# Messages and gates of a two-layer graph network: three products of rounded parts, or one product of plain fp32

## The chip, the cores and the metric

The kernel runs on one core of a Trainium2 chip. The metric is the time of one execution on the device, in microseconds (us). TensorE multiplies matrices, VectorE (DVE in the rows), ScalarE (ACT) and GpSimd (POOL) work element by element, and transfers are issued from SyncE (SP) and from GpSimd. PE in a row is TensorE multiplying, PEld is TensorE loading the stationary operand.

## The reference, cut to what matters

There are 3125 nodes with 256 features and 50000 edges, sorted by destination. The first layer is a typed attention over the edges; its output goes through a typed linear map `Wa`, a residual and a layer norm, and gives `x1`. The second layer multiplies every node by one of 16 relation matrices and weighs the result by a gate:

```python
all_msg = jnp.einsum('nf,rfo->rno', h, weight)        # 16 matrices of 256 x 256
msg = all_msg[rel_type, src] * norm
all_gate = jnp.einsum('nf,rf->rn', h, gate_weight[..., 0])
gate = jax.nn.sigmoid(all_gate[rel_type, src])[:, None]
msg = msg * gate
agg = jax.ops.segment_sum(msg, dst, num_segments=n_nodes)
return jax.nn.relu(agg)
```

Here `h` is `x1`. A second residual and layer norm follow. Everything is float32.

## The kernel before, in words

The nodes are cut into 26 tiles of 121. Three stages follow one another.

The first stage builds tables in memory: for every node its query, and for each of five edge types its key and value (`kv_table`). Seven steps of up to four tiles do it; each step ends when its stores have landed. Just before the last steps GpSimd also issues the loads of the 16 relation matrices (L594, two transfers of 2 MB) into `wr`, which is a view of the second half of the gather buffer `kv`.

The second stage has 26 rounds (`l0`), one a tile, each over the 2048 edges that end in the tile. In a round GpSimd gathers the edges' rows of `kv_table` (L607, 16 gathers), TensorE hands each edge its query by a product with a one-hot matrix (`hand_queries`, L760), VectorE multiplies and reduces to scores, a softmax runs over the sorted edges by scans (whose carry between partitions goes through TensorE: `turn_carry` L810, ScalarE's `keep_carry`, two scans, `turn_back` L816), and TensorE sums the weighted values (`aggregate`, L825, plain fp32). The rounds are a software pipeline: round r also normalises the tile of round r-1, multiplies it by `Wa` (`project`, L778, plain fp32), makes its `x1` and its gates (L794), and makes the messages of the tile of round r-2. Messages are made in 8 chunks of two relations (`message`, L802); ScalarE scales each chunk by the gate as it copies it out (`keep_message`, L1053), and SyncE stores two chunks at a time to the message table (L468). The order on every engine is written out by hand in `l0`: on TensorE, chunks 2 and 3 stand between `turn_carry` and `turn_back`, the other six between other steps. Rounds 0 and 1 have no messages yet; behind the last round the two last tiles' 16 chunks follow.

The third stage waits until all messages are stored. GpSimd then gathers message rows (L623, 416 gathers), and TensorE sums them for each tile (L914, plain fp32).

A message chunk before is a product in the format `float32r` of high and low parts. `x1T_r` and `wr_r` hold the rounded value (written by ScalarE) and what the rounding left (written by VectorE's `low_part`, L1195); `PASSES` multiplies high by high, high by low and low by high. So a chunk is 2 halves of the features x 3 = 6 matmuls with 512 columns. Gates are 6 matmuls of 16 columns. ScalarE and VectorE split the relation matrices into `wr_r` once, between the first stage and round 0 (L1109 and L1195), and GpSimd's gathers into the second half of `kv` wait for that (`wr_low`, L604).

Of the kernel before, what the change touches and what calls it, by code (L numbers as in the profile page):

```python
# [151 lines left out]
def build(nc, x, nt_rows, rec, dst_lines, norm, dst_grid, Wk, Wq, Wv, Ratt, Rmsg, pri, Wa, skip, Wr, gate_w, out):  # L152
# [11 lines left out]
    with ctx:  # L164
# [31 lines left out]
        gw = sb("gw", [P, HALVES, RT])  # L196
        gw_r = sb("gw_r", [P, 2, HALVES, RT], F32R)
        eps = sb("eps", [P, 1])
# [41 lines left out]
        with ExitStack() as l_life:  # L240
            def lsb(name, shape, dt=F32):
                return sb(name, shape, dt, l_life)
            xb = lsb("xb", [NODES, 2, C])
            x1 = lsb("x1", [NODES, 2, C])
            z = lsb("z", [NODES, C])
            kv = lsb("kv", [P, 2, U, ROW])
            with ExitStack() as m_life:
                def msb(name, shape, dt=F32):
                    return sb(name, shape, dt, m_life)
                wr_r = msb("wr_r", [P, 2, HALVES, RT, C], F32R)  # L250
                mstage = msb("mstage", [NODES, 2, RT // PARTS, C])
# [12 lines left out]
                hm = msb("hm", [NODES, NT, C])  # L264
                hmT = msb("hmT", [P, HALVES, NT, NODES])
                x1T_r = msb("x1T_r", [P, 2, 2, HALVES, NODES], F32R)
            onehot_w = lsb("onehot_w", [P, LB, U, NODES])
            mrows = kv[:, :, :, :].rearrange("p b u c -> p (b u c)")[:, 0:LB * U * C].rearrange(
                "p (b u c) -> p b u c", b=LB, u=U)


        wr = kv[:, 1, :, :].rearrange("p u c -> p (u c)")[:, 0:HALVES * RT * C].rearrange(
            "p (h r c) -> p h r c", h=HALVES, r=RT)

# [23 lines left out]
        ld_x0, ld_w, w_high, w_low = sem("ld_x0"), sems("ld_w", 3), sem("w_high"), sem("w_low")  # L298
        rel_high, rel_low, wr_high, wr_low, gw_high, gw_low = (sem(n) for n in (
            "rel_high", "rel_low", "wr_high", "wr_low", "gw_high", "gw_low"))  # L300
        const_ready, zeroed, rel_ready, ident_high = (sem(n) for n in (
# [26 lines left out]
            "wa_done", "xs_ready", "z_ready", "st_ready", "mv_ready", "sd_ready", "rstd_ready", "x1_ready"))  # L328
        x1T_filled, x1T_high, x1T_low, gate_psum, eg_ready, eg1_ready, gate_ready = (sem(n) for n in (
            "x1T_filled", "x1T_high", "x1T_low", "gate_psum", "eg_ready", "eg1_ready", "gate_ready"))  # L330
        m_filled, m_evac = sems("m_filled", 2), sems("m_evac", 2)
# [88 lines left out]
        def _(sp):  # L420
# [57 lines left out]
            load(Round(sp, 0, 0))  # L478
            sp.dma_start(wa[:, :, :, :], Wa.rearrange("t (h p) n -> p t h n", p=P)).then_inc(ld_wa, 16)
            rounds(sp, l0)  # L480
            store_messages(Round(sp, LAST, 0))
# [18 lines left out]
            with general(sp):  # L500
# [36 lines left out]
                for h in range(HALVES):  # L537
                    sp.dma_start(wr[:, h, :, :], Wr[:, h * P:(h + 1) * P, :].rearrange("r p n -> p r n")).then_inc(ld_wa, 16)

# [23 lines left out]
        def _(pool):  # L563
# [27 lines left out]

            pool.wait_ge(xm_ready, STEPS)
            for h in range(HALVES):
                pool.dma_start(wr[:, h, :, :], Wr[:, h * P:(h + 1) * P, :].rearrange("r p n -> p r n")).then_inc(ld_wr, 16)  # L594
            pool.wait_ge(tables_over, 1)
# [3 lines left out]
            def gather(pair):  # L599

                for par in range(2):
                    settle(pool, const_ready)
                    if isinstance(pair, int) and par == 1:
                        pool.wait_ge(wr_low, HALVES)  # L604
                    pool.wait_ge(idx_ready[par], pair)
# [50 lines left out]
        def _(pe):  # L656
# [78 lines left out]
            pe.wait_ge(tables_over, 1)  # L735
            pe.wait_ge(gw_high, 1)
            pe.wait_ge(gw_low, 1)

# [50 lines left out]
            def gates(f):  # L789
                pe.wait_ge(x1T_high, f.done)  # L790
                pe.wait_ge(x1T_low, f.done)
                terms = [(h, a, c) for h in range(HALVES) for a, c in PASSES]
                for n, (h, a, c) in enumerate(terms):
                    last = mm(b_gate, x1T_r[:, f.par, a, h, :], gw_r[:, c, h, :],  # L794
                              start=(n == 0), stop=(n == len(terms) - 1))
                last.then_inc(gate_psum, 1)

            def message(f, c):
                pe.wait_ge(m_evac[c % 2], f.nth(MB, c // 2 + MB))
                terms = [(h, a, w) for h in range(HALVES) for a, w in PASSES]  # L800
# [29 lines left out]
            def l0(r):  # L830
# [90 lines left out]
            with general(pe):  # L921
# [7 lines left out]

                pe.wait_ge(wr_high, 2 * HALVES)  # L930
                pe.wait_ge(wr_low, 2 * HALVES)

# [14 lines left out]
        def _(act):  # L947
# [13 lines left out]
            a(ident_r[:, :], ident[:, :], ACT.Copy).then_inc(ident_high, 1)  # L961
            act.wait_ge(ld_gw, 16)
            a(gw_r[:, 0, :, :], gw[:, :, :], ACT.Copy).then_inc(gw_high, 1)
            act.wait_ge(rel_ready, HALVES)
# [67 lines left out]
            def keep_x1T(f):  # L1032
                act.wait_ge(x1T_filled, f.done)
                a(x1T_r[:, f.par, 0, :, :], b_x1T.rearrange("p (h n) -> p h n", h=HALVES),
                  ACT.Copy).then_inc(x1T_high, 1)

# [30 lines left out]
            def l0(r):  # L1067
# [67 lines left out]
            with general(act):  # L1135
                with act.Fori(0, WINDOWS):
                    take(act, g_less, 1)
                    a(g_score, g_score, ACT.Exp).then_inc(g_exp, 1)
                for h in range(HALVES):
                    act.wait_ge(ld_wa, 16 * (1 + HALVES))  # L1140
                    a(wr_r[:, 0, h, :, :], wr[:, h, :, :], ACT.Copy).then_inc(wr_high, 1)

# [14 lines left out]
        def _(dve):  # L1157
# [64 lines left out]
            dve.wait_ge(gw_high, 1)  # L1222
            low_part(gw_r[:, 1, :, :], gw[:, :, :], gw_r[:, 0, :, :]).then_inc(gw_low, 1)
            dve.wait_ge(rel_high, 1)
# [137 lines left out]

            def keep_x1T_low(f):
                dve.wait_ge(x1T_high, f.done)
                low_part(x1T_r[:, f.par, 1, :, :], b_x1T.rearrange("p (h n) -> p h n", h=HALVES),
                         x1T_r[:, f.par, 0, :, :]).then_inc(x1T_low, 1)

            def make_gates(f):
# [41 lines left out]
            def l0(r):  # L1410
# [20 lines left out]
                weigh(r)  # L1431
                if f:
                    keep_x1T_low(f)

# [3 lines left out]
            dve.wait_ge(carry_ends, 1)  # L1438
            for h in range(HALVES):
# [7 lines left out]
            norm_rows(f)  # L1447
            keep_x1T_low(f)
            make_gates(f)
# [44 lines left out]
            with general(dve):  # L1494
# [37 lines left out]
                with dve.Fori(0, WINDOWS):  # L1532
# [4 lines left out]
                    v.tensor_tensor(g_score, g_score, g_run[:, 0:RW], ALU.subtract).then_inc(g_less, 1)  # L1537
                for h in range(HALVES):
                    dve.wait_ge(wr_high, HALVES + h + 1)
                    low_part(wr_r[:, 1, h, :, :], wr[:, h, :, :], wr_r[:, 0, h, :, :]).then_inc(wr_low, 1)  # L1540

# [13 lines left out]
                def tile0(r):  # L1555
# [14 lines left out]
                    norm_rows(r)  # L1570
                    keep_x1T_low(r)
                    make_gates(r)
# [61 lines left out]
```

## Time and profile before

| what | value |
|---|---|
| median of 3 runs | 1746.23 us (1743.18 to 1752.0) |
| profiled execution: its time, its span | 1745.54 us, 1743.9 us |
| TensorE busy, of the span | 1369.8 us, 79% |
| VectorE busy | 918.8 us, 53% |
| GpSimd busy | 902.5 us, 52% |
| matmuls of the messages (L802) | 1248, 325.7 us busy |

The share of busy time of an engine mixes the three stages. A stage's own limit is read from the stretch of the span that it takes: here 0 to 370 us for the tables, 370 to some 1200 us for the rounds, and from there to the end for the sums of messages.

### The profile page before, as it was taken

Reading aid. Unit: us, or ns where it says so; the run is one execution under the profiler, and the core shown is the slowest. Engines: PE = TensorE matmul, PEld = TensorE weight load, DVE = VectorE, ACT = ScalarE, POOL = GpSimd, SP = SyncE. Lnnn points to the kernel's source line nnn. Section 1 sums busy time; section 2 is a strip of 40 time slices with the busy share of each in tenths; the row PEclk is TensorE's granted clock in tenths of the full one; section 3 lists DMA queues with packets and bytes.
Section 4 is the critical chain, followed back from the end, with each engine's and each line's share of the span. In section 5 each row is a group of like instructions: output and inputs, shape, how many; then the busy total and the mean of one; then the engine's idle time right before and its main releaser. Section 6 shows DMA issues by size and latency. Waiting matters only on the chain.

```text
span 1743.9 us, 21317 instructions
## 1 busy us (share of the span) xinstructions
PE 1369.8 (79%) x6758; PEld 1125.6 (65%) x6758; DVE 918.8 (53%) x1927; ACT 492.3 (28%) x1056; POOL 902.5 (52%) x906
## 2 busy tenths in 40 slices
PE   2998999936999999999999999995555565565554
PEld 2887778835878888787878787873443344444343
DVE  6433335347777777877777777742223232222310
ACT  2222222222354454545454545452000000000000
POOL 1042000047665565656565656603777777777774
PEclk9998999967999999999999999997777777767876
DMA  7233433656667676767676766734434443443442
GB/s 147 84 113 112 136 136 136 233 158 184 203 217 242 200 245 201 247 197 250 198 239 213 234 225 217 242 86 119 115 116 117 117 121 115 116 117 115 121 117 68
DMA packets 103747, 286.54 MB, mean 164 GB/s; under 512 B 20689, under 2 KB 40308, under 8 KB 100560
## 3 DMA queue, kind: packets, MB, share of 16 engines
q0 software_dynamic: 56064, 169.35, 32.4%
q1 hardware_dynamic: 47642, 116.69, 20.9%
q8 instruction: 19, 0.31, 0.1%
q14 instruction: 22, 0.18, 0.0%
HBM read 189.33 MB, written 96.65 MB: 164 GB/s over the span
## 4 chain that ended last, share of the span: by engine, by line
PE 52%; POOL 24%; issue 9%; DVE 6%; DMA 6%; ACT 3%; ACTq 0%; DVEq 0%; SPq 0%; POOLq 0%
POOL kv L623 23%; PE bank L802 13%; PE bank L825 11%; PE bank L698 6%; PE bank L760 6%; DMA kv_table<-tstage 5%; PE bank L778 4%; PE bank L704 3%; PE bank L748 2%; DVE onehot_r L1310 2%; PE bank L715 2%; PE bank L722 1%; PE bank L770 1%; PE bank L794 1%; POOL kv L607 1%
## 5 line engine op out<-in xcount | busy, mean ns | idle before, releaser
L607 POOL DMA_INDIRECT kv<-kv_table,idx x416 | 470.7, 1132 | 288.6 <-DVE idx L1305 165.4
L623 POOL DMA_INDIRECT kv<-message_table,rows x416 | 394.8, 949 | 198.8 <-issue 126.4
L914 PE MATMUL bank<-kv,onehot_w 128*121 128x256 f32 x832 | 298.9, 537 | 236.8 <-DMA kv<-message_table,rows 236.8
L914 PEld LDWEIGHTS bank<-kv,onehot_w 128*121 128x121 f32 x832 | 221.6, 273 | 314.0 <-DMA kv<-message_table,rows 144.4
L802 PE MATMUL bank<-wr_r,x1T_r 128*121 128x512 f32 x1248 | 325.7, 404 | 3.9 <-ACT mstage L1053 3.0
L802 PEld LDWEIGHTS bank<-wr_r,x1T_r 128*121 128x121 f32 x1248 | 217.2, 183 | 56.0 <-ACT mstage L1053 8.3
L1053 ACT ACTIVATE mstage<-bank,gate 121x256 f32<-121x256 f32 x416 | 171.3, 472 | 176.6 <-PE bank L802 125.0
L1458 DVE SCALAR_TENSOR_TENSOR z<-bank,xb 121x256 f32<-121x256 f32 x26 | 11.0, 424 | 373.1 <-PE bank L914 220.7
L825 PE MATMUL bank<-kv,onehot_r 128*121 128x264 f32 x832 | 202.8, 392 | 0.0
L825 PEld LDWEIGHTS bank<-kv,onehot_r 128*121 128x121 f32 x832 | 150.6, 186 | 29.1
L1131 ACT ACTIVATE sd<-mv,eps 121x1 f32<-121x1 f32 x26 | 7.7, 294 | 527.4 <-DVE mv L1464 527.4
L1318 DVE TENSOR_TENSOR kv<-kv,bank 128x512 f32<-128x512 f32 x208 | 131.5, 673 | 40.0 <-PE bank L760 33.9
L760 PE MATMUL bank<-qb_r,onehotT_r 121*128 121x256 f32 x832 | 129.1, 300 | 10.4 <-DVE kv L1318 10.4
L1323 DVE TENSOR_REDUCE S<-kv 128x32 f32<-128x1024 f32 x104 | 127.1, 1222 | 10.7
L1408 DVE TENSOR_TENSOR kv<-kv 128x1024 f32<-128x1024 f32 x104 | 120.4, 1219 | 13.4 <-ACT kv L1063 13.4
L760 PEld LDWEIGHTS bank<-qb_r,onehotT_r 121*128 121x128 f32 x832 | 114.5, 198 | 15.4 <-issue 11.4
L698 PE MATMUL bank<-xmT_r,w_r 128*128 128x484 f32 (+1 forms) x504 | 112.5, 386 | 13.3 <-DVE xmT_r L1195 12.6
L1478 DVE TENSOR_SCALAR onehot_w<-iota_n,dstl,norms 128x121 f32<-128x121 f32 x416 | 108.6, 361 | 12.1 <-PE bank L802 11.5
L698 PEld LDWEIGHTS bank<-xmT_r,w_r 128*128 128x128 f32 x504 | 95.0, 201 | 29.5 <-ACT tstage L993 9.5
L1011 ACT ACTIVATE onehotT_r<-bank 121x512 fp32r<-121x512 f32 x104 | 62.5, 601 | 146.2 <-PE bank L748 146.2
L715 PE MATMUL bank<-rel_r,kvT_r 128*121 128x512 f32 x312 | 88.7, 419 | 8.9 <-ACT tstage L993 8.9
L748 PE MATMUL bank<-ident_r,onehot_r 128*121 128x128 f32 x416 | 71.5, 296 | 21.2 <-DVE onehot_r L1310 15.4
(137 smaller groups left out, 1397.8 us busy)
## 6 DMA issues: line engine op xcount, KB each, us to landing
message_table<-mstage SPq DMA_DIRECT2D x104, 484.0 KB
kv_table<-tstage SPq DMA_DIRECT2D x26, 1210.0 KB
kv<-kv_table,idx POOLq DMA_INDIRECT x416, 5.7
kv<-message_table,rows POOLq DMA_INDIRECT x416, 2.8
query_table<-qstage_r SPq DMA_DIRECT2D x26, 242.0 KB
qb_r<-query_table SPq DMA_DIRECT2D x26, 242.0 KB
kv<-in_Wr POOLq DMA_DIRECT2D x2, 2048.0 KB, 12.2
xb<-in_x SPq DMA_DIRECT2D x26, 121.0 KB
```

The costliest lines, as they stand in the source:

```text
L607: pool.indirect_dma_start(kv[:, par, u, 0:2 * C], None, ktab, bass.IndirectOffsetOnAxis(ap=idx[:, par, u:u + 1], axis=0)).then_inc(kv_land ...
L623: pool.indirect_dma_start(mrows[:, r.q, u, :], None, mtab, bass.IndirectOffsetOnAxis(ap=rows[:, 1, r.number, u:u + 1], axis=0)).then_inc(l ...
L698: last = mm(b[:, 0:plan.width], lhsT, rhs, start=(n == 0), stop=(n == len(terms) - 1))
L715: last = mm(b[:NODES, 0:4 * P], kvT_r[:, a, kk, h, o], rel_r[:, c, kk, h, 0:4, :], start=(n == 0), stop=(n == 2))
L760: last = mm(b_qe[pr % 2][:, q * C:(q + 1) * C], onehotT_r[:, 2 * pr + q, :], qb_r[:, r.par, part, :], start=(part == 0), stop=(part == 1))
L802: last = mm(b_m[c % 2][:NODES, :], x1T_r[:, f.par, a, h, :], wr_r[:, w, h, 2 * c:2 * c + 2, :], start=(n == 0), stop=(n == len(terms) - 1))
L825: last = mm(b_agg[:NODES, 0:C + H], onehot_r[:, r.par, u, :].bitcast(F32), kv[:, r.par, u, C:ROW], start=(u == 0), stop=(u == U - 1))
L914: last = mm(b_l[r.q][:NODES, 0:C], onehot_w[:, r.q, u, :], mrows[:, r.q, u, :], start=(u == 0), stop=(u == U - 1))
L1053: last = a(mstage[:, b % 2, q % (RT // PARTS), :], b_m[c % 2][:NODES, k * C:(k + 1) * C], ACT.Copy, scale=gate[:NODES, f.par, q:q + 1])
L1318: ins = v.tensor_tensor(k, k, b_qe[pr % 2][:, :].rearrange("p (a c) -> p a c", a=2), ALU.mult)
L1323: v.tensor_reduce(S[:, :, u:u + 4].rearrange("p h u -> p u h"), kv[:, r.par, u:u + 4, 0:C].rearrange("p u (h d) -> p u h d", h=H), AX.X, A ...
L1408: v.tensor_tensor(w, w, e, ALU.mult).then_inc(weighted[g], 1)
```

## The change

Messages and gates are multiplied in plain fp32: one matmul with `x1T` and `wr` (or `gw`) for each half of the features, where six matmuls of rounded parts stood. `x1T`, `wr` and `gw` are stored once, unrounded. ScalarE's rounding of `wr` and `gw` and VectorE's low parts of `wr`, `gw` and `x1T` are gone, and so is GpSimd's wait for `wr_low`. `wr` is now a buffer of its own in the memory of the second stage (32 KB a partition where `wr_r` took 64 KB), so that its load moves: from GpSimd's queue in the first stage to SyncE's queue behind the first stage, after `wa` and ahead of round 1's queries. TensorE waits for it in round 0, where it waited for the two parts.

```diff
-                wr_r = msb("wr_r", [P, 2, HALVES, RT, C], F32R)
+                wr = msb("wr", [P, HALVES, RT, C])
...
-                x1T_r = msb("x1T_r", [P, 2, 2, HALVES, NODES], F32R)
+                x1T = msb("x1T", [P, 2, HALVES, NODES])
...
             sp.dma_start(wa[:, :, :, :], Wa.rearrange("t (h p) n -> p t h n", p=P)).then_inc(ld_wa, 16)
+            for h in range(HALVES):
+                sp.dma_start(wr[:, h, :, :], Wr[:, h * P:(h + 1) * P, :].rearrange("r p n -> p r n")).then_inc(ld_wr, 16)
             rounds(sp, l0)
...
-            pool.wait_ge(xm_ready, STEPS)
-            for h in range(HALVES):
-                pool.dma_start(wr[:, h, :, :], Wr[:, h * P:(h + 1) * P, :].rearrange("r p n -> p r n")).then_inc(ld_wr, 16)
...
-                    if isinstance(pair, int) and par == 1:
-                        pool.wait_ge(wr_low, HALVES)
...
             def gates(f):
-                pe.wait_ge(x1T_high, f.done)
-                pe.wait_ge(x1T_low, f.done)
-                terms = [(h, a, c) for h in range(HALVES) for a, c in PASSES]
-                for n, (h, a, c) in enumerate(terms):
-                    last = mm(b_gate, x1T_r[:, f.par, a, h, :], gw_r[:, c, h, :],
-                              start=(n == 0), stop=(n == len(terms) - 1))
+                pe.wait_ge(x1T_ready, f.done)
+                for h in range(HALVES):
+                    last = mm(b_gate, x1T[:, f.par, h, :], gw[:, h, :], start=(h == 0), stop=(h == HALVES - 1))
...
             def message(f, c):
                 pe.wait_ge(m_evac[c % 2], f.nth(MB, c // 2 + MB))
-                terms = [(h, a, w) for h in range(HALVES) for a, w in PASSES]
-                for n, (h, a, w) in enumerate(terms):
-                    last = mm(b_m[c % 2][:NODES, :], x1T_r[:, f.par, a, h, :], wr_r[:, w, h, 2 * c:2 * c + 2, :],
-                              start=(n == 0), stop=(n == len(terms) - 1))
+                for h in range(HALVES):
+                    last = mm(b_m[c % 2][:NODES, :], x1T[:, f.par, h, :], wr[:, h, 2 * c:2 * c + 2, :],
+                              start=(h == 0), stop=(h == HALVES - 1))
...
                 if r.first:
-                    pe.wait_ge(wr_high, HALVES)
-                    pe.wait_ge(wr_low, HALVES)
+                    pe.wait_ge(ld_wr, 16 * HALVES)
...
-            act.wait_ge(ld_wr, 16 * HALVES)
             for g in range(G):
                 keep_onehotT(Round(act, 0, 0), g)
-                if g % 2 == 0:
-                    a(wr_r[:, 0, g // 2, :, :], wr[:, g // 2, :, :], ACT.Copy).then_inc(wr_high, 1)
...
-                if f:
-                    keep_x1T_low(f)
...
             dve.wait_ge(carry_ends, 1)
-            for h in range(HALVES):
-                dve.wait_ge(wr_high, h + 1)
-                low_part(wr_r[:, 1, h, :, :], wr[:, h, :, :], wr_r[:, 0, h, :, :]).then_inc(wr_low, 1)
```

On TensorE the order of the steps stays, and the count of message matmuls changes. First a steady round before, from the turned rows of the last tile (L770) over chunk 1, `project` and `turn_carry` to `turn_back` (L816); the x behind a row counts the program's matmuls, of which one in plain fp32 (L778, L825) is two instructions in the trace.

```order
L770 MATMUL bank<-ident,hm 128x121 x3
L802 MATMUL bank<-wr_r,x1T_r 121x512 x6
L778 MATMUL bank<-wa,hmT 121x256 x6
L810 MATMUL bank<-ident,FB 8x128
L810 MATMUL bank<-ident,gsum 8x128
L810 MATMUL bank<-ident,FB 8x128
L810 MATMUL bank<-ident,gsum 8x128
...
L802 MATMUL bank<-wr_r,x1T_r 121x512 x12
L816 MATMUL bank<-ident,carry 128x8
```

The same place of TensorE's program in the changed kernel, where lines have moved up (L788 is `message`, L802 is now `turn_back`):

```order
L760 MATMUL bank<-ident,hm 128x121 x3
L788 MATMUL bank<-wr,x1T 121x512 x2
L768 MATMUL bank<-wa,hmT 121x256 x6
L796 MATMUL bank<-ident,FB 8x128
L796 MATMUL bank<-ident,gsum 8x128
L796 MATMUL bank<-ident,FB 8x128
L796 MATMUL bank<-ident,gsum 8x128
...
L788 MATMUL bank<-wr,x1T 121x512 x4
L802 MATMUL bank<-ident,carry 128x8
```

No step changed its place; 6 matmuls of rounded parts became 2 of fp32, and 12 became 4.

On SyncE's queue the place is the end of the first stage and the start of the rounds; first before:

```order
L447 DMA kv_table<-tstage 121x2560
L455 DMA qb_r<-query_table 121x512
L458 DMA xb<-in_x 121x256
L479 DMA wa<-in_Wa 128x6x256
L455 DMA qb_r<-query_table 121x512
L458 DMA xb<-in_x 121x256
```

The same place in the changed kernel:

```order
L441 DMA kv_table<-tstage 121x2560
L449 DMA qb_r<-query_table 121x512
L452 DMA xb<-in_x 121x256
L473 DMA wa<-in_Wa 128x6x256
L475 DMA wr<-in_Wr 128x16x256 x2
L449 DMA qb_r<-query_table 121x512
L452 DMA xb<-in_x 121x256
```

The 4 MB of `wr` now stand in this queue ahead of round 1's queries (the second `qb_r`), and run beside the first gathers.

## Rows read from the trace of the kernel before

**Rows 1.** The page: busy time of the engines, and TensorE's granted clock in 40 slices.

```profile
PE 1369.8 (79%) x6758; PEld 1125.6 (65%) x6758; DVE 918.8 (53%) x1927; ACT 492.3 (28%) x1056; POOL 902.5 (52%) x906
...
PEclk9998999967999999999999999997777777767876
```

**Rows 2.** Windows by stage: busy us and instructions of each engine, clock, DMA share.

```profile
core 0: us, PE busy (x) PEld busy (x) DVE busy (x) ACT busy (x) POOL busy (x), PEclk, DMA share, GB/s
...
440.00:1161.00 721.00, 697.61 (x3849) 584.84 (x3849) 556.78 (x962) 351.90 (x787) 417.81 (x375) 1.00 0.68 218
...
1202.00:1744.00 542.00, 298.86 (x832) 221.64 (x832) 141.68 (x519) 7.65 (x26) 394.82 (x416) 0.74 0.39 112
```

**Rows 3.** Chain of waits through one steady round: start, us, what.

```profile
796.74 3.56 PE bank L825 x16
...
801.68 0.54 PE bank L794 x6
802.22 1.88 PE bank L825 x8
...
810.05 0.31 PE bank L770 x3
810.36 1.39 PE bank L802 x6
...
814.40 2.59 PE bank L778 x12
816.99 0.45 PE bank L810 x4
...
821.08 0.83 ACT mstage L1053 x2
...
821.96 1.66 PE bank L802 x6
...
826.59 3.56 PE bank L825 x16
```

**Rows 4.** Timeline of the same round, TensorE around `turn_back`.

```profile
817.18 3.02 PE L802 MATMUL bank<-wr_r,x1T_r 128*121 128x512 f32 x12
...
821.08 0.20 PE L816 MATMUL bank<-ident,carry 8*128 8x8 f32 x1 [0.87 <-DVE carry L1387]
```

**Rows 5.** Group of the message matmuls: busy us, mean ns, idle before.

```profile
L802 PE MATMUL bank<-wr_r,x1T_r 128*121 128x512 f32 x1248 | 325.7, 404 | 3.9 <-ACT mstage L1053 3.0
```

**Rows 6.** Timeline of round 0: the split of `wr`, and the gathers beside it.

```profile
378.07 4.43 DVE L1195 TENSOR_TENSOR wr_r<-kv,wr_r 128x4096 fp32r<-128x4096 f32 x1 [5.51 <-ACT wr_r L1109]
...
378.79 4.53 POOL L607 DMA_INDIRECT kv<-kv_table,idx  x1 [0.30 <-issue]
...
383.62 0.95 POOL L607 DMA_INDIRECT kv<-kv_table,idx  x1 [0.30 <-issue]
383.75 4.42 DVE L1195 TENSOR_TENSOR wr_r<-kv,wr_r 128x4096 fp32r<-128x4096 f32 x1 [1.26 <-ACT wr_r L1109]
...
384.87 4.12 POOL L607 DMA_INDIRECT kv<-kv_table,idx  x1 [0.30 <-issue]
...
401.49 1.28 DVE L1318 TENSOR_TENSOR kv<-kv,bank 128x512 f32<-128x512 f32 x2 [2.30 <-DMA kv<-kv_table,idx]
...
407.73 0.24 PE L816 MATMUL bank<-ident,carry 8*128 8x8 f32 x1 [1.78 <-DVE carry L1387]
```

**Rows 7.** Window in which `wr` is loaded in the first stage; columns as in rows 2.

```profile
305.00:323.00 18.00, 18.00 (x134) 16.69 (x133) 7.86 (x14) 6.72 (x13) 1.84 (x2) 1.00 0.85 272
```

**Rows 8.** Chain of waits behind the last round.

```profile
1182.61 2.90 PE bank L802 x12
...
1186.40 4.41 DMA message_table<-mstage
...
1191.72 3.07 PE bank L802 x12
```

More of the change, by code:

```diff
@@ L196, in build @@
         gw = sb("gw", [P, HALVES, RT])
-        gw_r = sb("gw_r", [P, 2, HALVES, RT], F32R)
         eps = sb("eps", [P, 1])
@@ L269, in build @@
                 "p (b u c) -> p b u c", b=LB, u=U)
-        wr = kv[:, 1, :, :].rearrange("p u c -> p (u c)")[:, 0:HALVES * RT * C].rearrange(
-            "p (h r c) -> p h r c", h=HALVES, r=RT)
         g_rec_w = FB[:, :, :, :].rearrange("p k h u -> p (k h u)").bitcast(I32)[:, 0:U * FIELDS].rearrange(
@@ L298, in build @@
         ld_x0, ld_w, w_high, w_low = sem("ld_x0"), sems("ld_w", 3), sem("w_high"), sem("w_low")
-        rel_high, rel_low, wr_high, wr_low, gw_high, gw_low = (sem(n) for n in (
-            "rel_high", "rel_low", "wr_high", "wr_low", "gw_high", "gw_low"))
+        rel_high, rel_low = sem("rel_high"), sem("rel_low")
         const_ready, zeroed, rel_ready, ident_high = (sem(n) for n in (
@@ L328, in build @@
             "wa_done", "xs_ready", "z_ready", "st_ready", "mv_ready", "sd_ready", "rstd_ready", "x1_ready"))
-        x1T_filled, x1T_high, x1T_low, gate_psum, eg_ready, eg1_ready, gate_ready = (sem(n) for n in (
-            "x1T_filled", "x1T_high", "x1T_low", "gate_psum", "eg_ready", "eg1_ready", "gate_ready"))
+        x1T_filled, x1T_ready, gate_psum, eg_ready, eg1_ready, gate_ready = (sem(n) for n in (
+            "x1T_filled", "x1T_ready", "gate_psum", "eg_ready", "eg1_ready", "gate_ready"))
         m_filled, m_evac = sems("m_filled", 2), sems("m_evac", 2)
@@ L537, in _ @@
                 for h in range(HALVES):
-                    sp.dma_start(wr[:, h, :, :], Wr[:, h * P:(h + 1) * P, :].rearrange("r p n -> p r n")).then_inc(ld_wa, 16)
+                    sp.dma_start(wr[:, h, :, :], Wr[:, h * P:(h + 1) * P, :].rearrange("r p n -> p r n")).then_inc(ld_wr, 16)
                 def tile0(f):
@@ L735, in _ @@
             pe.wait_ge(tables_over, 1)
-            pe.wait_ge(gw_high, 1)
-            pe.wait_ge(gw_low, 1)
+            pe.wait_ge(ld_gw, 16)
             def turn_onehot(r, g):
@@ L928, in sum_windows @@
                         last.then_inc(g_summed, 1)
-                pe.wait_ge(wr_high, 2 * HALVES)
-                pe.wait_ge(wr_low, 2 * HALVES)
+                pe.wait_ge(ld_wr, 2 * 16 * HALVES)
                 def tile0(f):
@@ L961, in _ @@
             a(ident_r[:, :], ident[:, :], ACT.Copy).then_inc(ident_high, 1)
-            act.wait_ge(ld_gw, 16)
-            a(gw_r[:, 0, :, :], gw[:, :, :], ACT.Copy).then_inc(gw_high, 1)
             act.wait_ge(rel_ready, HALVES)
@@ L1033, in keep_x1T @@
                 act.wait_ge(x1T_filled, f.done)
-                a(x1T_r[:, f.par, 0, :, :], b_x1T.rearrange("p (h n) -> p h n", h=HALVES),
-                  ACT.Copy).then_inc(x1T_high, 1)
+                a(x1T[:, f.par, :, :], b_x1T.rearrange("p (h n) -> p h n", h=HALVES), ACT.Copy).then_inc(x1T_ready, 1)
             def gate_exps(f):
@@ L1138, in _ @@
                     a(g_score, g_score, ACT.Exp).then_inc(g_exp, 1)
-                for h in range(HALVES):
-                    act.wait_ge(ld_wa, 16 * (1 + HALVES))
-                    a(wr_r[:, 0, h, :, :], wr[:, h, :, :], ACT.Copy).then_inc(wr_high, 1)
                 def tile0(f):
@@ L1221, in _ @@
                                        ALU.mult, ALU.mult).then_inc(rel_ready, 1)
-            dve.wait_ge(gw_high, 1)
-            low_part(gw_r[:, 1, :, :], gw[:, :, :], gw_r[:, 0, :, :]).then_inc(gw_low, 1)
             dve.wait_ge(rel_high, 1)
@@ L1361, in norm_rows @@
                                 ALU.subtract, ALU.mult).then_inc(x1_ready, 1)
[L1363 to L1366, printed above, removed]
             def make_gates(f):
@@ L1438, in _ @@
             dve.wait_ge(carry_ends, 1)
-            for h in range(HALVES):
-                dve.wait_ge(wr_high, h + 1)
-                low_part(wr_r[:, 1, h, :, :], wr[:, h, :, :], wr_r[:, 0, h, :, :]).then_inc(wr_low, 1)
             rounds(dve, l0)
@@ L1447, in _ @@
             norm_rows(f)
-            keep_x1T_low(f)
             make_gates(f)
@@ L1537, in _ @@
                     v.tensor_tensor(g_score, g_score, g_run[:, 0:RW], ALU.subtract).then_inc(g_less, 1)
-                for h in range(HALVES):
-                    dve.wait_ge(wr_high, HALVES + h + 1)
-                    low_part(wr_r[:, 1, h, :, :], wr[:, h, :, :], wr_r[:, 0, h, :, :]).then_inc(wr_low, 1)
                 def begin(tile, hot, field, types):
@@ L1570, in tile0 @@
                     norm_rows(r)
-                    keep_x1T_low(r)
                     make_gates(r)
```

## The prediction

> **What bounds the kernel now.** The page comes first, and misleads if only its shares are read: TensorE is busy 79% of the span, VectorE and GpSimd about half [rows 1]. The windows by stage divide that up. From 440 to 1161 us, in the rounds that hold the messages, TensorE is busy 697.61 of 721 us at the full clock (1.00, the level of 2.4 GHz), and VectorE, next in length, 556.78 [rows 2]. In the last stage TensorE is busy little more than half the time, and GpSimd, 394.82 of 542 us, issues gathers [rows 2]; nothing that the change touches runs there. So the rounds decide, and in them TensorE.
>
> The chain of waits shows a round as a sequence. From one `aggregate` at 796.74 to the next at 826.59 a round takes 29.85 us [rows 3]. The chain stays on TensorE but for one piece: at 816.99 + 0.45 = 817.44 it leaves `turn_carry`, runs over ScalarE (the carry, the deviation's table loads, the copy of chunk 2) and comes back at 821.96 for chunk 4 [rows 3]. In these 4.5 us TensorE makes chunks 2 and 3 beside the chain, 12 matmuls, and then stands idle for 0.87 us before `turn_back` [rows 4]. The timeline is needed here because the chain alone doesn't show work that lies beside it. The reader should see: of the 8 chunks of a round, six are on the path that sets its length, and two have 0.87 us of room.
>
> **The price of a pass.** A plain fp32 matmul of this shape isn't in the trace, but plain fp32 is: `aggregate` and `project` have two instructions for each matmul of the program. Sixteen with 264 columns take 3.56 us, 222.5 ns each; twelve with 256 columns take 2.59 us, 215.8 ns each [rows 3]. The difference is 6.7 ns for 8 columns, 0.84 ns a column, which is two cycles at 2.4 GHz. With 512 columns a pass is then 215.8 + 256 x 0.833 = 429 ns (an estimate from these rows), a matmul two passes, and a chunk, two halves, 4 x 429 = 1.72 us. Behind a group of small matmuls fp32 pays something at its start: eight of `aggregate` take 1.88 us, 0.10 more than 8 x 222.5 ns [rows 3]. That makes 1.82 us. The chunk of now takes 1.39 us in the same chain [rows 3], start included (six times 512 columns at one cycle each are 1.28). So a chunk grows by 0.43 us; I take 0.42. If the start's cost vanished with the change, it would be 1.72 - 1.39 = 0.33, the low bound.
>
> **A steady round.** Six chunks on the chain: 6 x 0.42 = 2.52 us. Chunks 2 and 3 grow by 0.84 us, and the idle 0.87 us before `turn_back` [rows 4] covers it: what ends that wait is VectorE's scan of the carry, whose inputs come from `turn_carry` and `project`, both ahead of these chunks. Without this cover it would be 0.84 us more a round. Gates: six matmuls of 16 columns take 0.54 us [rows 3], 0.09 each, ruled by the loading of weights and not by columns. They become four. From below, 4 x 0.09 = 0.36; from above, the longest pass of fp32 that the rows show with 256 columns, 4 x 0.216 = 0.86; the nearest row is fp32 with few columns, the turned rows of L770, 0.31 for three [rows 3], so 0.41, a gain of 0.1. A round grows by 2.52 - 0.10 = 2.4 us to 32.3. There are 24 rounds with messages: 58 us.
>
> VectorE's low part of `x1T`, 26 small subtractions, and ScalarE's part of that step are counted at nothing: VectorE is busy 556.78 of 721 us, and TensorE's work hides it [rows 2]. If TensorE weren't the bound, they would be worth what they take.
>
> **Behind the last round.** 16 chunks: at most 16 x 0.42 = 6.7 us. Part is made beside ScalarE's table loads and beside stores: between two pairs of chunks (2.90 and 3.07 us) stands a store of 4.41 us [rows 8]. On the way lie chunks 0 to 3 of the first tile, its last pair, and the first and last pair of the second, ten chunks, 4.2 us; with one pair more hidden and the gates' gain, 2.5 is the low end. I take 4.
>
> **Between the tables and round 0.** Two subtractions of 4.43 and 4.42 us go, and with them two gathers that last 4.53 and 4.12 us beside them instead of 0.95: 3.58 + 3.17 = 6.75 us by which the 16 gathers could be done earlier [rows 6]. VectorE's last score waits for those gathers at 401.49 [rows 6], so the whole 6.75 could come off. Against it stands the moved load. SyncE's queue holds 5.35 MB from 370 us on (queries, a tile of `x`, `wa`, `wr`), and the 16 gathers move 16 x 128 rows x 2 KB = 4.19 MB. While `wr` was loaded beside table stores, 272 GB/s moved at a share of 0.85 [rows 7], so 320 GB/s would be all that the engines give; 9.5 MB are then 30 us, ending at 400, and at 272 GB/s 35 us, ending at 405. TensorE waits for `wr` ahead of `turn_back`, now at 407.73 [rows 6], which without the gathers' delay would be at 401. So from -6.8 us (the load disturbs nothing) to +4 (gathers end at 405 instead of some 401); between them I take -2. Removing the load from the first stage gains nothing: TensorE was busy 18.00 of 18.00 us beside it [rows 7].
>
> **The sum.** 58 + 4 - 2 = +60 us. The profiled execution took 1745.54 us with a span of 1743.9; the median of the three runs, 1746.23, is 0.04% from it, so no correction is made. Forecast: 1745.5 + 60 = 1805 us. The bounds together: low, 24 x (6 x 0.33 - 0.18) + 2.5 - 6.8 = +39; high, chunks 2 and 3 uncovered and gates at 0.86, 24 x (8 x 0.42 + 0.32) + 6.7 + 4 = +99.
>
> **The rivals.**
>
> *Half rate.* If plain fp32 with 512 columns took two passes of one cycle a column, a chunk would be 4 x 0.216 + 0.10 = 0.96 us, 0.43 less than now. Six chunks a round: -2.6, with the gates -2.7; 24 rounds: -64; with -2 behind the rounds and -2 ahead of them, about 1678 us, faster. It would need 222.5 ns to be the time of loading weights, not of columns. For it: two rows of nearly equal columns are a short lever for a slope. Against it: L810 loads only 8 columns of weights and moves 128 in fp32, and takes 0.45 / 4 = 112 ns, again nearly two cycles a column; and weights of 121 to 128 columns load in 0.09 to 0.10 us where little else is to do (L794, L770) [rows 3]. The Trainium skill's page Perfetto Trace Analysis, section Engine Utilization, sets the array's output rate for FP32_LOW_HIGH at half; read as the rate of the whole product, this is that rival. Its page FP8 and Floating Point Precision, section TensorE Precision Notes, counts four passes for true fp32; by it a product costs four times 512 columns, and the sum comes out as forecast. The point from which it decides: below 1.39 us a chunk. 4%.
>
> *Nothing covered.* Something else is late where I count on cover: ScalarE's copies of chunks 2 and 3 stand behind table loads, and if their end moves with the chunks, chunk 4 starts as much later. Then all eight chunks count, and with dear gates 24 x 3.7 + 7 = +95, about 1840 us. The chain speaks against it: it enters ScalarE from `turn_carry`, not from a chunk [rows 3]. 8%.
>
> *The load in the way.* `wr` and the gathers share the transfer engines, and round 1's queries stand behind `wr` in the queue. If `wr` got only 100 GB/s of them, it would land at 423 us, and round 0 would end some 15 us later than now: about 1822 us. For it: the gathers alone want 256 KB in 1.25 us (0.95 and 0.30 of issue [rows 6]), 210 GB/s. Against it: a share of one half of 320 GB/s gives 404 us. The Trainium skill, page DMA: Bandwidth & Descriptors, section Queues, rings and completion order, says that an engine takes its queues in turn, packet by packet; by that neither starves, and no row here shows the two together. 8%.
>
> *No difference.* TensorE's growth could hide in waits elsewhere in the round. TensorE idles 23 of 721 us [rows 2], and L802 waits 3.9 us in all [rows 5], so there is no room. 2%.
>
> **How the numbers follow.** The forecast has 78%, and its own range is 1784 to 1830. A difference under 0.5%, some 9 us, is about what a measurement of this kernel can't tell from none. Slower by more: 78 + 8 + 8 = 94%; faster 4%; the same 2%. The range that leaves out no more than 2 in 10 cuts the corner in which all low bounds meet and the case without cover: 1789 to 1828.
>
> **What would show it.** In the changed profile: message matmuls, 832 instead of 1248, spaced by 429 ns; a round of 32.3 us; the wait before `turn_back` near zero; gates about 0.4 us; no gather of more than 2.5 us in round 0, and `turn_back` there between 400 and 408 us; the last stage as long as before. Wrong would be a spacing near 216 ns, a wait on ScalarE ahead of chunk 4 that has grown, or TensorE idle for the load in round 0.

## The result, and the profile after

The changed kernel takes 1789.08 us (median of 8 runs, 1785.82 to 1791.51) where the kernel before, beside it on the same chip, takes 1746.31 us (8 runs): a ratio of 1.0243, 95% interval 1.0229 to 1.0257. It is slower, as forecast, but by 43 us where 60 were forecast. The profiled execution of the changed kernel took 1788.83 us, with a span of 1787.2 us; 43.3 us more span than before.

The page after the change, busy time and TensorE's clock in 40 slices:

```profile
PE 1429.7 (80%) x6290; PEld 1043.6 (58%) x6290; DVE 902.2 (50%) x1898; ACT 487.2 (27%) x1053; POOL 898.6 (50%) x904
...
PEclk9999999958999999999999999998777677767876
```

TensorE has 468 instructions less than in [rows 1] and is busy 60 us longer. The windows by stage (columns as in [rows 2]), one over the rounds with messages and one over the last stage:

```profile
437.00:1203.00 766.00, 758.50 (x3428) 513.07 (x3427) 549.43 (x944) 354.28 (x789) 420.04 (x375) 1.00 0.65 205
...
1248.00:1787.00 539.00, 299.14 (x832) 221.57 (x832) 138.26 (x499) 7.66 (x26) 391.61 (x412) 0.74 0.39 112
```

In the rounds TensorE now idles 7.5 of 766 us, where it idled 23 of 721 [rows 2], still at a granted clock of 1.00. The last stage is what it was. The group of the message matmuls, which answers to [rows 5]:

```profile
L788 PE MATMUL bank<-wr,x1T 128*121 128x512 f32 x832 | 384.1, 595 | 2.5 <-ACT mstage L1034 2.0
```

832 instructions instead of 1248 and 58 us more busy time. The mean of 595 ns of one is no price, for neighbours overlap; the price of a chunk is read from the chain. One steady round after the change, start, us and what (compare [rows 3]; L788 is `message`, two matmuls and so four instructions a chunk):

```profile
814.31 3.56 PE bank L811 x16
...
819.24 0.34 PE bank L782 x4
819.58 1.87 PE bank L811 x8
...
824.60 3.43 PE bank L788 x8
...
828.34 1.72 PE bank L788 x4
...
833.05 2.60 PE bank L768 x12
...
835.68 0.43 DVE z L1321
...
836.77 2.18 DVE onehot_r L1283
...
840.61 1.98 PE bank L788 x4
...
844.17 1.72 PE bank L788 x4
845.89 3.56 PE bank L811 x16
```

A round is 845.89 - 814.31 = 31.58 us, 1.73 more than the 29.85 of [rows 3]. A chunk is 1.72 us (chunk 4, with a wait ahead of it, 1.98 instead of 1.66), two chunks 3.43, so 0.43 us for each of an fp32 matmul's two instructions; against 1.39 a chunk grows by 0.33. The gates (L782) take 0.34 instead of 0.54. So 6 x 0.33 - 0.20 = 1.78, which is the 1.73 of the round to within what rows of 0.01 us resolve. Chunks 2 and 3 are not in the chain, which runs over VectorE in that place. The timeline shows them there, the answer to [rows 4]:

```profile
835.92 3.60 PE L788 MATMUL bank<-wr,x1T 128*121 128x512 f32 x8
839.73 0.20 PE L802 MATMUL bank<-ident,carry 8*128 8x8 f32 x1 [0.22 <-DVE carry L1355]
```

The idle time before `turn_back` is down from 0.87 to 0.22 us: by the chain's price the two chunks grew by 2 x 0.33 = 0.66 us, and 0.65 us of idle time went. What ends the wait is VectorE's carry, as before.

Round 0, the timeline that answers to [rows 6] (the end of the tables, the issue of the moved load, the sixteenth gather, the last score, `turn_back`):

```profile
367.02 0.07 DVE L1274 MEMSET den<- 128x8 f32 x1
...
368.70 12.15 SPq L475 DMA_DIRECT2D wr<-in_Wr  x2
...
388.12 0.95 POOL L598 DMA_INDIRECT kv<-kv_table,idx  x1 [0.30 <-issue]
...
394.23 1.28 DVE L1291 TENSOR_TENSOR kv<-kv,bank 128x512 f32<-128x512 f32 x2 [2.45 <-DMA kv<-kv_table,idx]
...
404.81 0.27 PE L802 MATMUL bank<-ident,carry 8*128 8x8 f32 x1 [6.06 <-DMA wr<-in_Wr]
```

The sixteenth gather is issued 21.1 us after the end of the tables. Before, it was issued 27.8 us after it:

```profile
398.05 0.94 POOL L607 DMA_INDIRECT kv<-kv_table,idx  x1 [0.30 <-issue]
```

The last score comes 27.2 us after the end of the tables, where it came 31.3 after it (the same `den` row stood at 370.24). But `turn_back` comes 37.8 us after it, where it came 37.5 us after it before: TensorE stands idle for 6.06 us, and the load of `wr` ends that wait. Behind the last round, in the chain (compare [rows 8]):

```profile
1221.88 13.84 PE bank L788 x32
...
1236.61 5.62 DMA message_table<-mstage
```

The last tile's eight chunks now run in one piece, with the stores beside them; the store of 4.41 us that stood between chunks in [rows 8] is off the chain.

**Where the 43.3 us of span lie.** Each line is the difference of two starts, after against before: end of the tables (`den`) 367.02 against 370.24, -3.2; from there to `turn_back` of round 0, +0.3; from the first `aggregate` of round 0 to that of round 25, 782.3 against 740.8, +41.5; from there to the first gather of messages, 51.2 against 49.0, +2.2; the rest, the last stage, +2.5. So 41.5 of 43.3 are the rounds, 1.73 us for each of the 24 with messages. The -3.2 and +2.5 lie in stages that the change hardly touches; how much such a stage moves by itself is seen below.

### The profile page after: what moved, and what is told of

Same layout as the page of the kernel before. It is cut to its first block, busy times and chain, and to the rows that moved or that the text cites. A ratio compares the mean times of both kernels' runs of the same rounds, so it can differ in the third digit from the quotient of the medians.

```text
span 1787.2 us, 20319 instructions
## 1 busy us (share of the span) xinstructions
PE 1429.7 (80%) x6290; PEld 1043.6 (58%) x6290; DVE 902.2 (50%) x1898; ACT 487.2 (27%) x1053; POOL 898.6 (50%) x904
## 4 chain that ended last, share of the span: by engine, by line
PE 53%; POOL 22%; issue 8%; DMA 7%; DVE 6%; ACT 2%; SPq 0%; ACTq 0%; DVEq 0%; POOLq 0%
POOL kv L614 22%; PE bank L788 16%; PE bank L811 11%; PE bank L689 6%; PE bank L750 5%; DMA kv_table<-tstage 4%; PE bank L768 4%; PE bank L695 3%; DVE onehot_r L1283 3%; PE bank L738 2%; PE bank L706 2%; DMA wr<-in_Wr 2%; PE bank L713 1%; PE bank L760 1%; PE bank L660 1%
## 5 line engine op out<-in xcount | busy, mean ns | idle before, releaser
L788 PE MATMUL bank<-wr,x1T 128*121 128x512 f32 x832 | 384.1, 595 | 2.5 <-ACT mstage L1034 2.0
L788 PEld LDWEIGHTS bank<-wr,x1T 128*121 128x121 f32 x832 | 141.6, 184 | 137.9 <-issue 129.2
L750 PE MATMUL bank<-qb_r,onehotT_r 121*128 121x256 f32 x832 | 138.6, 311 | 8.4 <-DVE kv L1291 8.4
L738 PE MATMUL bank<-ident_r,onehot_r 128*121 128x128 f32 x416 | 80.7, 319 | 18.6 <-DVE onehot_r L1283 15.0
```

The source lines that it names most:

```text
L738: last = mm(b_ohT[:NODES, q * P:(q + 1) * P], onehot_r[:, r.par, g * GU + q, :], ident_r[:, :], start=True, stop=True)
L750: last = mm(b_qe[pr % 2][:, q * C:(q + 1) * C], onehotT_r[:, 2 * pr + q, :], qb_r[:, r.par, part, :], start=(part == 0), stop=(part == 1))
L788: last = mm(b_m[c % 2][:NODES, :], x1T[:, f.par, h, :], wr[:, h, 2 * c:2 * c + 2, :], start=(h == 0), stop=(h == HALVES - 1))
```

## The experiments

Eight kernels follow: three that price a chunk of rounded products, two that take the same work from two places of a round, and three that do one part of the change in another way or alone.

**One product of three.** The kernel before with high by high alone.

```
-                terms = [(h, a, w) for h in range(HALVES) for a, w in PASSES]
+                terms = [(h, a, w) for h in range(HALVES) for a, w in ((0, 0),)]
```

> The kernel before, with messages made of one product (high by high): 2 matmuls a chunk instead of 6; the two products with low parts are left out. Two theories of the 1.39 us that a chunk of 6 takes. EACH: every rounded matmul of 512 columns costs 0.232 us by itself and a group has no price at its start. START (the prediction's reading): each costs 0.214 us, and a group of them pays 0.10 us at its start. Chunk 1, behind the turned rows of the last tile, as the chain of waits gives it: EACH 2 x 0.232 = 0.46 us; START 0.10 + 2 x 0.214 = 0.53 us. The round: six chunks shed 0.93 (EACH) or 0.86 (START), so TensorE would need some 24.3 or 24.7 us of it, near VectorE's 23.4 busy; 24 to 26 us in both, and some 1620 to 1650 us in all.

Measured: one run, 1705.24 us against 1745.18 before. Two thirds of the message matmuls were gone, and 40 us came of it, not 100. Its chain, and its window over the rounds (columns as in [rows 2]):

```profile
785.31 0.49 PE bank L802 x2
...
802.72 4.86 PE bank L825 x16
...
822.58 2.18 DVE onehot_r L1310
...
832.04 3.87 PE bank L825 x16
```

```profile
440.00:1150.00 710.00, 620.51 (x3128) 499.92 (x3127) 555.93 (x971) 357.56 (x828) 438.76 (x371) 0.89 0.72 225
```

A chunk is 0.49 us, between the 0.46 of EACH and the 0.53 of START, but the round shown is 29.32. TensorE idles 89 of 710 us, the chain goes over VectorE and ScalarE, and the granted clock is 0.89 instead of 1.00: the same 16 instructions of `aggregate` that took 3.56 us [rows 3] take 4.86. The expectation missed both; TensorE is the bound of the rounds only by a little, and the price of a chunk can't be carried far downwards.

**Four products of rounded parts.** The other direction, where TensorE stays the bound: low by low is added.

```
-                terms = [(h, a, w) for h in range(HALVES) for a, w in PASSES]
+                terms = [(h, a, w) for h in range(HALVES) for a, w in PASSES + ((1, 1),)]
```

> The kernel before, with a fourth product (low by low) in the messages: 8 matmuls a chunk instead of 6, all of the result and more kept. EACH: chunk 1 takes 8 x 0.232 = 1.86 us, a round 29.85 + 6 x 0.464 + 0.06 (chunks 2 and 3 grow by 0.93, of which 0.87 is covered) = 32.7 us, in all 24 x 2.84 + 5 = 73 us more, 1819. START: chunk 1 takes 0.10 + 8 x 0.214 = 1.81 us, a round 32.4 us, in all some 66 us more, 1812. By EACH this is also slower than plain fp32 with its 1.72 us a chunk; by the prediction's 1.82 us for fp32 the two would have been equal.

Measured: one run, 1812.0 us against 1745.18. Its chain:

```profile
804.92 3.67 PE bank L802 x16
...
812.02 1.85 PE bank L802 x8
```

Two more matmuls add 0.46 us to a chunk, 0.23 each. With x6 at 1.39 [rows 3] and x2 at 0.49 above, 4 matmuls lie between 0.49 and 1.39: 0.225 each. And sixteen in one row take 3.67 us, 0.23 each, where one start and sixteen times START's 0.214 would be 3.52. So a rounded matmul of 512 columns takes some 0.23 us where its columns alone, one cycle each, are 0.213, and most of a chunk's excess goes with the number of its matmuls; at most some 0.04 us of it could be one start (0.49 less 2 x 0.225). The time came out at START's 1812, the price of a matmul at EACH's; the price is what the rows show directly. Four rounded products, 1.85 us, are slower than plain fp32, 1.72.

**Narrow weights.** What are the 18 ns? The four middle matmuls of a chunk load 32 columns of weights instead of 121.

```
-                    last = mm(b_m[c % 2][:NODES, :], x1T_r[:, f.par, a, h, :], wr_r[:, w, h, 2 * c:2 * c + 2, :],
+                    m = NODES if n in (0, len(terms) - 1) else 32
+                    last = mm(b_m[c % 2][:m, :], x1T_r[:, f.par, a, h, :m], wr_r[:, w, h, 2 * c:2 * c + 2, :],
```

> The kernel before, in which the four middle matmuls of a message chunk load only 32 columns of weights instead of 121 and so make 32 rows of the product (three of the six products are left out for the other rows, the first and the last matmul are whole). The question is what the 18 ns are that a rounded matmul takes over the 0.213 us of its 512 columns: a chunk of six is 1.39 us, of eight 1.85, and in plain fp32 no such excess is seen. Theory WEIGHTS: the excess comes with the loading of the weights, in proportion to their columns, so four of six matmuls lose three quarters of it, 4 x 13 ns = 0.05 us: a chunk 1.33 to 1.34 us, a round of 29.85 - 6 x 0.05 = 29.5 us, a time of some 1738 us. Theory COLUMNS: the excess belongs to the streaming of rounded columns or to the handover between any two matmuls and doesn't ask how wide the weights are: a chunk 1.39, a round 29.85, a time of 1745 us.

Measured: one run, 1741.33 us against 1748.06. Its chain:

```profile
791.15 1.39 PE bank L803 x6
792.54 3.56 PE bank L826 x16
...
822.37 3.56 PE bank L826 x16
```

A chunk stays at 1.39 and the round at 29.83: COLUMNS. The width of the loaded weights is not what costs the 18 ns; whether they come with the rounded columns, or with a part of a load or of the step from one matmul to the next that is the same for 32 and 121 columns, stays open. The 6.7 us of its time aren't in the rounds. Its first stage is that of the kernel before, instruction for instruction, and ends at

```profile
365.89 0.07 DVE L1302 MEMSET den<- 128x8 f32 x1
```

4.35 us earlier than in the profile before. So a stage that nothing touched moves by over 4 us between executions, and the -3.2 us of the changed kernel's tables is no gain that could be claimed for it.

**Half of chunks 2 and 3, half of chunks 4 and 5.** The same work is taken out of the changed kernel at two places: under the wait before `turn_back`, and on the chain. One of two matmuls of these chunks is left out.

```
-                for h in range(HALVES):
+                halves = 1 if c in (2, 3) else HALVES
+                for h in range(halves):
                     last = mm(b_m[c % 2][:NODES, :], x1T[:, f.par, h, :], wr[:, h, 2 * c:2 * c + 2, :],
-                              start=(h == 0), stop=(h == HALVES - 1))
+                              start=(h == 0), stop=(h == halves - 1))
```

> The changed kernel with chunks 2 and 3 made from one half of the features alone (one of two matmuls is left out, so these four relations' messages lack half of their sum). Two instructions of 0.43 us less in each of the two chunks, 1.72 us of TensorE a round, out of the place between turn_carry and turn_back. Theory COVER: what ends the wait before turn_back is VectorE's scan of the carry, so the 1.72 us come back as idle time there, 0.22 + 1.72 = 1.94 us, the round stays at 31.58 us, and only the few chunks 2 and 3 behind the last round count, at most 4 x 0.86 = 3.4 us: ratio to the kernel before 1.022 to 1.0243. Theory ALL COUNT: a chunk's price is paid wherever it stands, since ScalarE's copies and chunk 4 behind them follow: a round 29.9 us, 24 x 1.72 = 41 us less, ratio some 1.000.

Measured: 1806.98 us (4 runs), ratio to before 1.0363 [1.0343, 1.0384]; its span of 1805.8 us is 18.6 us longer than the changed kernel's, although work was left out. The timeline around two of its `turn_back`:

```profile
787.88 0.20 PE L803 MATMUL bank<-ident,carry 8*128 8x8 f32 x1 [1.94 <-DVE carry L1356]
788.75 1.98 PE L789 MATMUL bank<-wr,x1T 128*121 128x512 f32 x4
...
819.47 0.20 PE L803 MATMUL bank<-ident,carry 8*128 8x8 f32 x1 [1.94 <-DVE carry L1356]
```

The idle time is 1.94 us to the hundredth, as COVER said, and from one of these `turn_back` to the next it is 31.59 us, the changed kernel's round. What neither theory had comes behind the second: windows (columns as in [rows 2]) before it, over chunk 4, and after it:

```profile
815.60:819.40 3.80, 1.94 (x7) 0.61 (x4) 3.64 (x7) 3.48 (x5) 3.19 (x3) 1.00 0.92 308
820.35:823.80 3.45, 3.45 (x6) 1.46 (x7) 2.90 (x5) 1.51 (x4) 2.84 (x3) 0.55 0.91 327
824.40:827.30 2.90, 2.90 (x15) 1.92 (x15) 2.90 (x4) 1.59 (x4) 2.60 (x2) 1.00 0.81 284
```

Chunk 4 takes 3.45 us instead of 1.98 at a granted clock of 0.55, close to the lower level of 1.2 GHz, after TensorE has stood idle for 1.94 us; the round of this chunk, from the `aggregate` before it to the one behind it, is 33.28 us. It happens in 12 of the 24 rounds with messages; from the first `aggregate` of round 0 to that of round 25 they add 20.4 us to the changed kernel's time, 1.7 each, and the stretches ahead of that and behind it together are 1.8 us shorter, which makes the 18.6. In the changed kernel, with 0.22 us of idle time at this place, chunk 4 takes 1.98 us in every round.

> The changed kernel with chunks 4 and 5 made from one half of the features alone (as in the kernel with chunks 2 and 3, so these four relations' messages lack half of their sum). The same 1.72 us of TensorE less a round, out of places between turn_back and the first aggregate. Both theories expect them to count in full: a round 31.58 - 1.72 = 29.86 us, 24 rounds 41 us, behind the last round up to 3.4 more: about 1745 us, ratio 0.998 to 1.001. A rival here, LATE ELSEWHERE: with shorter chunks the chain moves to VectorE or ScalarE, as it did where two thirds of all message matmuls were left out, and the round stays above 30.3 us.

Measured: 1755.38 us (4 runs), ratio 1.0074 [1.0050, 1.0099]. Its chain:

```profile
823.55 1.55 ACT mstage L1035 x4
825.10 0.49 ACT onehotT_r L994
...
827.48 0.86 PE bank L789 x2
828.34 1.78 PE bank L812 x8
```

The `aggregate` before this one starts at 798.11 in the same chain, so a round is 30.23 us: 1.35 of the 1.72 came off. The rest is LATE ELSEWHERE in a small way: the chain now waits for ScalarE's copies of chunks 2 and 3 and the turned one-hot that stands behind them. So the same 1.72 us of matmuls are worth some 32 us on the chain (24 x 1.35), and less than nothing under the cover. The round stays below the 30.3 us that LATE ELSEWHERE asked for, and above the 29.86 of its rival: both had the size wrong.

**The load behind round 1's loads.** The changed kernel, with `wr` issued later on SyncE's queue and waited for at the end of round 1, where the first chunk needs it.

```
+                if r.first:
+                    for h in range(HALVES):
+                        sp.dma_start(wr[:, h, :, :], Wr[:, h * P:(h + 1) * P, :].rearrange("r p n -> p r n")).then_inc(ld_wr, 16)
...
-            for h in range(HALVES):
-                sp.dma_start(wr[:, h, :, :], Wr[:, h * P:(h + 1) * P, :].rearrange("r p n -> p r n")).then_inc(ld_wr, 16)
...
-                if r.first:
-                    pe.wait_ge(ld_wr, 16 * HALVES)
...
+                if isinstance(r.i, int) and r.number == 1:
+                    pe.wait_ge(ld_wr, 16 * HALVES)
```

> The changed kernel, with the load of the relation matrices issued behind round 1's queries and rows of x, and TensorE's wait for them moved from round 0 to the end of round 1, ahead of the first message. It undoes the load in the way alone. In the changed kernel TensorE stood 6.06 us in round 0 for that load. If that wait ended last there, turn_back of round 0 comes 4.5 to 6 us earlier after the end of the tables (32 to 33 us after it instead of 37.8) and the whole is 4 to 6 us faster than the changed kernel: ratio to the kernel before 1.0210 instead of 1.0243. Rival: the gathers share the transfers, and VectorE waits for them instead: at most 1 us.

Measured: 1784.81 us (5 runs), ratio 1.0233 [1.0208, 1.0257], which overlaps the changed kernel's. The timeline of its round 0:

```profile
366.55 0.07 DVE L1275 MEMSET den<- 128x8 f32 x1
...
369.14 14.77 SPq L470 DMA_DIRECT2D wr<-in_Wr  x2
...
387.63 0.95 POOL L599 DMA_INDIRECT kv<-kv_table,idx  x1 [0.31 <-issue]
...
393.80 1.28 DVE L1292 TENSOR_TENSOR kv<-kv,bank 128x512 f32<-128x512 f32 x2 [2.51 <-DMA kv<-kv_table,idx]
...
400.04 0.24 PE L803 MATMUL bank<-ident,carry 8*128 8x8 f32 x1 [1.78 <-DVE carry L1356]
```

`turn_back` comes 33.5 us after the tables instead of 37.8, and TensorE no longer waits for the load: 4.3 us are regained there, a little less than the 4.5 to 6 expected. The load itself still runs beside the gathers of round 0, for behind round 1's two small loads it is issued at 369.14 us, 2.6 us after the tables where it was 1.7; what the kernel tests is the wait. The profiled span is 4.1 us shorter, but the ratio of the times fell by 0.001 where the expectation had 0.0033: the step is shown by the profile, the gain in time is not.

**The gates alone.** The kernel before, with the gates in plain fp32 and the messages as they were. ScalarE makes one copy of `x1T` more for it, and the rounded parts of `gw` are gone.

```
-                terms = [(h, a, c) for h in range(HALVES) for a, c in PASSES]
-                for n, (h, a, c) in enumerate(terms):
-                    last = mm(b_gate, x1T_r[:, f.par, a, h, :], gw_r[:, c, h, :],
-                              start=(n == 0), stop=(n == len(terms) - 1))
+                for h in range(HALVES):
+                    last = mm(b_gate, x1T[:, h, :], gw[:, h, :], start=(h == 0), stop=(h == HALVES - 1))
...
```

> The kernel before with the gates alone in plain fp32 (ScalarE writes an unrounded copy of the turned rows as well); messages stay products of rounded parts. Gates in the chain of waits fall from 0.54 to 0.34 us as in the changed kernel, 0.20 us in each of 24 rounds: a round of 29.65 us and -5 us in all, ratio 0.9972. Rival: the further copy on ScalarE (0.37 us) makes the next copy of a chunk late and gives the gain back: ratio 1.000.

Measured: 1738.09 us (12 runs) against 1745.06 (17 runs), ratio 0.9965 [0.9952, 0.9978]. Its chain has

```profile
793.29 3.56 PE bank L821 x16
...
798.23 0.33 PE bank L791 x4
...
822.92 3.56 PE bank L821 x16
```

0.33 us for the gates and a round of 29.63, 0.22 less than before: this part of the change is a small gain, 0.35% with an interval that leaves out none, and the messages alone cost more than the whole.

**The gates, and the split of `wr` in pieces.** The gathers of [rows 6] that last 4.53 and 4.12 us beside VectorE's subtractions can be freed without a change of the product: each low part of half of `wr` is cut into eight subtractions of 512 columns.

```
-                low_part(wr_r[:, 1, h, :, :], wr[:, h, :, :], wr_r[:, 0, h, :, :]).then_inc(wr_low, 1)
+                for q in range(0, RT, 2):
+                    part = low_part(wr_r[:, 1, h, q:q + 2, :], wr[:, h, q:q + 2, :], wr_r[:, 0, h, q:q + 2, :])
+                part.then_inc(wr_low, 1)
...
```

> The gates in plain fp32 as in the other kernel, and VectorE's low parts of the relation matrices, ahead of round 0, cut from two instructions of 4.43 us into 16 of some 0.67 us. In the kernel before, two gathers of round 0 lasted 4.53 and 4.12 us beside those two. If a gather has to wait only for the end of the one subtraction that runs, it gets in between pieces: gathers of at most 1.7 us, the last score of round 0 some 4 us earlier, and -4 us against the kernel with fp32 gates alone, ratio 0.995. Rival: pieces that follow one another without a gap keep the gathers out as long as before: no difference to the kernel with fp32 gates alone, or 1 us worse for the pieces' own starts.

Measured: 1733.06 us (6 runs), ratio 0.9943 [0.9925, 0.9961]: 0.6% below the kernel before, and by the medians 5.0 us below the kernel with the gates alone, though the intervals of the two ratios overlap by a little. Its timeline:

```profile
377.15 4.99 DVE L1191 TENSOR_TENSOR wr_r<-kv,wr_r 128x512 fp32r<-128x512 f32 x8 [5.51 <-ACT wr_r L1105]
377.88 1.39 POOL L607 DMA_INDIRECT kv<-kv_table,idx  x1 [0.30 <-issue]
...
395.33 1.27 DVE L1312 TENSOR_TENSOR kv<-kv,bank 128x512 f32<-128x512 f32 x2
```

The longest gather beside the subtractions is 1.39 us, and the last score comes 26.0 us after the end of the tables (369.31 here), where it took 31.7 in the kernel with the gates alone; these 5.7 us are the size of the difference in time.

## Why the prediction was right in its direction and wrong in its size

- **TensorE bounds the rounds: right.** 41.5 of the 43.3 us are the rounds, and the round grew by what its six chunks on the chain grew, less the gates.
- **The price of a pass, 429 ns: right.** Two chunks take 3.43 us, eight instructions of 0.43. The rival *Half rate* is refuted; it needed 0.22. The Trainium skill's page Perfetto Trace Analysis, section Engine Utilization, halves the array's rate for FP32_LOW_HIGH: if that is the mode of plain fp32 here, it holds for each of a matmul's two instructions (0.43 us against 0.213 for 512 columns at a cycle each), and the whole product runs at a quarter.
- **The growth of a chunk, 0.42 us: wrong, and this is the step that failed.** It was 0.33. The prediction took 0.10 us from `aggregate` behind small matmuls, called it fp32's cost at a start, and laid it on every chunk. The chunks don't show it: alone, behind the three small matmuls of L760, 1.72, in pairs 3.43. Only chunk 4 takes 0.26 more, and it took 0.27 more before (1.66 against 1.39), so none of that is growth. `aggregate` itself still takes 1.87 us for eight behind the gates: the 0.10 belong to it. And the 1.39 of before was read as columns with a start included, while the runs with two, six, eight and sixteen rounded matmuls show an excess that goes with their number. The bound of 0.33 was named and set aside. 6 x 0.09 x 24 = 13 us of the 17 that the forecast is too high.
- **Gates, -0.10 a round: right in sign, half of the size.** -0.20 after the change and -0.21 alone. Four instructions took 0.34 us, less than the bound from below of 0.36: each one fewer saved 0.10, not the mean of 0.09. 2.4 us of the 17.
- **Chunks 2 and 3 under the wait of 0.87 us: right.** 0.87 became 0.22, with the same engine ending the wait, and the kernel with half of them gone keeps its round of 31.59 wherever the clock stays. *Nothing covered* would have cost 24 x 0.66 = 16 us more.
- **Behind the last round, +4: +2.2.** The store that stood between chunks [rows 8] is off the chain; that it went under TensorE's longer work is the likely reason, not tested apart.
- **Between the tables and round 0, -2: +0.3.** Both mechanisms that the prediction weighed are there. The gathers became free at the size that was priced: the sixteenth is issued 6.7 us earlier after the end of the tables. But only 4.0 of these reach the last score. It starts 6.1 us after that gather's issue, where it started 3.4 us after it before, and 3.9 in the kernel with the gates alone; in the kernel with the load behind round 1's loads, where `wr` is loaded beside the gathers too, it is 6.2. So the loss of 2.7 us goes with the load beside the gathers; no run takes the load away alone. Then TensorE waited 6.06 us until `wr` had landed, 4.3 of them longer than for the carry, which is one of the signs of being wrong that the prediction named. *The load in the way* thus happened, but small: `wr` was there 37.8 us after the end of the tables, where an even share would have been 34 and the rival's 100 GB/s 53. The Trainium skill, page DMA: Bandwidth & Descriptors, section Queues, rings and completion order, has the transfer engines take their queues in turn; the trace agrees so far that neither side starved: the load, issued at 368.70, had landed by 404.81, and the 16 gathers' last score began at 394.23 beside it.
- **The sum.** The measured 1789.08 us lies at the range's low end of 1789; as a difference, 42.8 us between the two medians, it lies just below the 43.5 that this end meant. The range cut off the corner of low bounds that belonged to the one price for which the nearest row was a poor likeness.

## What to carry to other kernels

Price an operation from rows of its own shape and its own neighbours: a small remainder read behind a different group (here 0.10 us) may belong to that group, and multiplied by 144 chunks it was most of the error. Three rounded products cost less than one plain fp32 product and four cost more, so a change of format is decided by counting passes at their measured spacing, not by counting instructions. Before taking work away from an engine, ask whether its absence leaves the engine idle: here the time under the cover was worth nothing, and with the lower clock behind it, it cost.

## What the runs showed that was not expected

- Work left out under the wait made the span 18.6 us longer: TensorE's granted clock was 0.55 over chunk 4 after 1.94 us of idle time, in 12 of 24 rounds; after 0.22 and 0.87 us of it the rounds were granted 1.00. The kernel with one product has the same in larger size, 0.89 over the rounds.
- A rounded matmul of 512 columns takes 0.23 us, and with 32 instead of 121 columns of weights no less; an instruction of plain fp32 over 512 columns takes 0.43, with no such excess.
- GpSimd's gathers last 4.53 and 4.12 us beside VectorE's subtractions of 4096 columns, and at most 1.39 beside the same work in pieces of 512 columns: at these two sizes a gather's loss went with the length of one VectorE instruction, not with their sum.
